# A recurrent block with a gated layer on one core: new engine orders, six hid chunks on VectorE, more warm-ups

**Profile.** The page is one execution under the profiler, slowest core; times in us unless marked ns, Lnnn a source line. Parts: engine busy times, 40 slices in busy tenths (PEclk is TensorE's granted clock), DMA queues, the critical chain, the costliest instruction groups (busy, mean ns, idle before and its releaser), DMA issues.

```text
span 109.8 us, 1609 instructions
## 1 busy us (share of the span) xinstructions
PE 99.6 (91%) x332; PEld 55.8 (51%) x332; DVE 99.4 (91%) x204; ACT 93.4 (85%) x155; POOL 67.1 (61%) x102
## 2 busy tenths in 40 slices
PE   4889899999699999999999999999989999999710
PEld 4867445564246374447554554764424555436400
DVE  1779999998699999998999899999999999999850
ACT  3543869999979999999999999999998999999600
POOL 3049999968747799999698769584644125500000
PEclk9999999999999999999999999999999999999996
DMA  2999300000000000000024000000000020002344
GB/s 75 293 308 290 90 0 0 0 6 0 3 0 3 0 0 0 0 0 0 0 66 128 0 6 0 0 0 3 0 0 0 0 96 3 0 0 96 101 143 147
DMA packets 9450, 5.09 MB, mean 46 GB/s; under 512 B 480, under 2 KB 9184, under 8 KB 9440
## 3 DMA queue, kind: packets, MB, share of 16 engines
q1 hardware_dynamic: 8752, 4.72, 15.0%
q10 hardware_dynamic: 688, 0.27, 0.9%
HBM read 2.89 MB, written 2.10 MB: 45 GB/s over the span
## 4 chain that ended last, share of the span: by engine, by line
PE 51%; issue 15%; POOL 12%; DVE 7%; ACT 6%; DMA 4%; DVEq 1%; POOLq 0%; ACTq 0%
PE bank L627 11%; PE bank L677 10%; PE bank L658 5%; PE bank L665 5%; PE bank L648 4%; POOL xn L358 4%; PE bank L650 4%; PE bank L649 4%; PE bank L640 3%; PE bank L612 3%; DMA x_sb<-x 2%; POOL xT_lo L380 2%; DMA block_out<-res 2%; POOL gap_max L414 2%; PE bank L686 2%
## 5 line engine op out<-in xcount | busy, mean ns | idle before, releaser
L677 PE MATMUL bank<-hid,w_c 128*128 128x512 f32 x64 | 30.8, 593 | 0.3 <-ACT hid L513 0.3
L627 PE MATMUL bank<-mixed,w_in 128*128 128x512 f32 x48 | 24.0, 599 | 1.1 <-POOL mixed L398 1.1
L513 ACT ACTIVATE hid<-bank,vec 128x512 f32<-128x512 f32 x28 | 18.8, 684 | 2.7 <-PE bank L640 1.7
L677 PEld LDWEIGHTS bank<-hid,w_c 128*128 128x128 f32 x64 | 11.9, 189 | 12.6 <-issue 11.6
L783 DVE SCALAR_TENSOR_TENSOR mixed<-step_x,vec,bank 128x511 f32<-128x511 f32 x24 | 17.3, 736 | 0.0
L648 PE MATMUL bank<-xT_hi,w_hi 128*128 128x512 f32 x28 | 15.7, 560 | 0.0
L358 POOL TENSOR_SCALAR xn<-x_sb,neg_mean,rstd 128x128 f32<-128x128 f32 x28 | 14.1, 519 | 0.1
L627 PEld LDWEIGHTS bank<-mixed,w_in 128*128 128x128 f32 x48 | 8.3, 189 | 9.3 <-issue 8.2
L422 POOL TENSOR_TENSOR dv<-v_sb 128x512 f32<-128x512 f32 x8 | 8.9, 1108 | 6.2 <-ACT v_sb L566 6.2
L822 DVE TENSOR_TENSOR_SCAN dev<-keep,dv 128x512 f32<-128x512 f32 x8 | 11.5, 1437 | 0.6 <-issue 0.3
L650 PE MATMUL bank<-xT_lo,w_hi 128*128 128x512 f32 x28 | 11.1, 395 | 0.0
(11 more groups left out here) (72 smaller groups left out, 205.2 us busy)
## 6 DMA issues: line engine op xcount, KB each, us to landing
x_sb<-x SPq DMA_DIRECT2D x7, 256.0 KB, 5.5
block_out<-res SPq DMA_DIRECT2D x7, 256.0 KB, 2.3
w_in<-w SPq DMA_DIRECT2D x2, 256.0 KB, 4.1
w_in<-squares SPq DMA_DIRECT2D x1, 256.0 KB, 4.3
x_sb<-x SPq DMA_DIRECT2D x1, 128.0 KB, 2.6
x_sb<-x ACTq DMA_DIRECT2D x1, 128.0 KB, 2.9
block_out<-res SPq DMA_DIRECT2D x1, 128.0 KB, 2.1
block_out<-res ACTq DMA_DIRECT2D x1, 128.0 KB, 2.4
```

What stands on the lines that cost most here:

```text
L513: act.activation(hid[b % 2][:, f, :], ps(f"up{f}", b)[:, :], ACT.Relu, bias=vec[:, B1_COLUMN + f:B1_COLUMN + f + 1]).then_inc(done["act", ...
L627: pe.matmul(ps(name, b)[:, :], w_in[:, which, :], mixed[b % 2][:, which, :], start=True, stop=True).then_inc(done["pe", name], 1)
L677: pe.matmul(ps("z", b)[:, :], w2_c[:, f, :], hid[b % 2][:, f, :], start=False, stop=chunks_of(b)[-1] == f"z{f}", skip_group_check=True).th ...
```

**Starting point.**

| | us |
|---|---|
| time, median of 2 runs | 112.76 (112.73 to 112.80) |
| the profiled execution, own time | 111.64 |
| its span in the profile | 109.8 |
| TensorE busy | 99.6 (91%) |
| VectorE busy | 99.4 (91%) |
| ScalarE busy | 93.4 (85%) |
| GpSimd busy | 67.1 (61%) |
| mean granted TensorE clock | 0.991 |

**Computes.**

```python
xn = _layernorm(x)                                   # (8, 512, 128)
# recurrence: mixed inputs, then a scan over the 512 steps
k_in = xn * mk + shifted * (1 - mk)                  # the same for v, r
k, v, r = k_in @ Wk, v_in @ Wv, sigmoid(r_in @ Wr)
max_st = maximum(mx + td, ck)
num, den = e1s * num + e2s * cv, e1s * den + e2s
out = (e1 * num + e2 * cv) / (e1 * den + e2)
s = (r * out) @ Wo
# gate
h = relu(xn @ w1[0] + b1[0]); z = xn + h @ w2[0] + b2[0]
g = silu(_layernorm(z) * gamma + beta)
block_out = x + s * g
```

**Patch.** All four engines get a new order, and the banks a new succession (cut below). Two more hidden chunks go from ScalarE to VectorE (six in place of four), ScalarE's list has seven pairs of table loads (`ln_exp`, `silu_set`) in place of six, and on GpSimd the steps are placed elsewhere against VectorE's `dev`. At the end of VectorE's list `res:5` now stands behind `res:6` and both halves of `prod:7`. TensorE does 8 warm-up products in place of 7, one between the two halves of the first transposes, and 4 in place of 2 behind them.

```diff
--- before.py
+++ after.py
@@ -10,8 +10,9 @@
 LN_EPS = 1e-5
 MX_START = -1e38
 FP32_MAX = 3.4028234e38
-WARM_UP = 7
-KEEP_WARM = 2
+WARM_UP = 8
+KEEP_WARM_BETWEEN = 1
+KEEP_WARM = 4
 LN_EXP_TABLES = "natural_log_exp_and_others"
 SILU_TABLES = "silu_and_others"
 
@@ -20,54 +21,54 @@
 SQUARES = ["k", "v", "r", "o"]
 
 
-GROUPS = {1: [1], 2: [2, 3], 4: [4, 5, 6, 7]}
+GROUPS = {0: [0], 1: [1], 2: [2, 3], 4: [4, 5, 6, 7]}
 
 
 PROGRAM = {
     "pe": """
-        b2m T.a:0 T.b:0 up3.a:0 up2.a:0 up0.a:0 up3.b:0 up1.a:0 up1.b:0 up0.b:0 up2.b:0 T:1 k:0 v:0
-        z2:0 k:1 up3:1 up2:1 z0:0 T:2 z3:0 up1:1 up0:1 z3:1 z2:1 up0:2 z1:0 up3:2 z0:1 z1:1 r:0
-        up1:2 k:2 v:1 z3:2 var:1 var:0 z1:2 T:3 up2:2 z0:2 r:1 v:2 z2:2 up0:3 up3:3 up2:3 r:2 T:4
-        up1:3 k:3 z2:3 z0:3 z1:3 var:2 s:0 z3:3 up3:4 k:4 T:5 up0:4 up2:4 var:3 s:1 back:0 v:3 up1:4
-        back:1 z3:4 z0:4 v:4 s:2 up2:5 z1:4 z2:4 r:3 T:6 up1:5 r:4 z2:5 k:5 var:4 up3:5 up0:5 T:7
-        up1:6 v:5 up0:6 up2:6 s:3 up3:6 r:5 k:6 z1:5 z0:5 z3:5 k:7 z3:6 var:5 z1:6 z0:6 z2:6 v:6
-        back:2 var:6 up1:7 up2:7 up3:7 v:7 s:4 z2:7 up0:7 r:6 r:7 z1:7 z3:7 z0:7 back:3 s:5 var.b:7
-        var.a:7 back:4 s:6 s.b:7 back:5 s.a:7 back:6 back.a:7 back.b:7
+        T.a:0 T.b:0 b2m up1.a:0 up3.a:0 up0.a:0 up2.a:0 up0.b:0 up3.b:0 up2.b:0 up1.b:0 k:0 v:0 T:1
+        z0:0 z1:0 k:1 up1:1 up3:1 up0:1 z3:0 T:2 up2:1 z2:0 z3:1 r:0 z0:1 z2:1 var:0 z1:1 v:1 up1:2
+        k:2 up0:2 z1:2 up2:2 up3:2 T:3 z0:2 var:1 z2:2 v:2 r:1 up1:3 up0:3 z3:2 up2:3 up3:3 k:3 z1:3
+        T:4 z0:3 z3:3 z2:3 r:2 s:0 var:2 var:3 k:4 up1:4 up2:4 s:1 back:0 T:5 up0:4 z1:4 up3:4 v:3
+        v:4 up1:5 z2:4 r:3 z0:4 back:1 z1:5 z3:4 up3:5 k:5 T:6 up2:5 r:4 z3:5 var:4 s:2 z2:5 up0:5
+        T:7 v:5 up1:6 z0:5 up2:6 k:6 up0:6 z1:6 up3:6 r:5 z2:6 k:7 var:5 s:3 z0:6 z3:6 up0:7 v:6
+        var:6 up1:7 back:2 v:7 s:4 z0:7 up3:7 r:7 r:6 up2:7 z1:7 z3:7 z2:7 back:3 s:5 var.b:7
+        var.a:7 back:4 s:6 back:5 s.a:7 back:6 s.b:7 back.a:7 back.b:7
     """,
     "act": """
-        ln_exp ve.a:0 rs.a:0 neg_td ve.b:0 rs.b:0 w1_hi xT.a:0 xT.b:0 wo ve:1 rs:1 hid0:0 xT:1
-        xT_hi:1 hid2:0 v_sb:0 ve:2 rs:2 hid3:0 hid1:0 hid3:1 hid2:1 e_keep:0 xT:2 e_new:0 e_keep:1
-        e_new:1 hid1:1 ln_den:0 hid0:1 ln_den:1 silu_set th_g:0 hid3:2 hid0:2 th_a:0 th_g:1 th_a:1
-        sq:1 sq:0 th_r:0 hid1:2 v_sb:1 ln_exp ln_var:1 ln_var:0 e_new:2 e_keep:2 xT:3 hid2:2 rstd2:1
-        rstd2:0 ve:4 rs:4 ln_den:2 silu_set th_r:1 v_sb:2 hid3:3 th_g:2 hid2:3 silu:0 hid1:3 th_a:2
-        xT:4 th_r:2 sq:2 silu:1 ln_exp ln_var:2 rstd2:2 sq:3 e_keep:3 e_new:3 hid3:4 hid0:4 xT:5
-        hid2:4 ln_var:3 e_keep:4 e_new:4 ln_den:3 v_sb:3 hid1:4 rstd2:3 ln_den:4 silu_set th_g:3
-        silu:2 v_sb:4 hid2:5 th_a:3 th_g:4 silu:3 th_r:3 xT:6 th_a:4 hid1:5 sq:4 th_r:4 ln_exp
-        ln_var:4 hid3:5 rstd2:4 xT:7 hid0:5 e_new:5 e_keep:5 hid0:6 v_sb:5 hid2:6 ln_den:5 silu_set
-        th_g:5 silu:4 hid3:6 th_r:5 th_a:5 sq:5 ln_exp e_new:6 e_keep:6 ln_var:5 rstd2:5 e_keep:7
-        sq:6 ln_den:6 e_new:7 v_sb:6 ln_var:6 rstd2:6 ln_den:7 hid2:7 silu_set th_g:6 v_sb:7 th_a:6
-        th_g:7 silu:5 hid0:7 th_a:7 th_r:7 silu:6 th_r:6 sq.a:7 sq.b:7 ln_exp ln_var.b:7 ln_var.a:7
-        rstd2.b:7 rstd2.a:7 silu_set silu.a:7 silu.b:7
+        ln_exp ve.a:0 rs.a:0 ve.b:0 rs.b:0 xT.a:0 xT.b:0 neg_td w1_hi wo ve:1 rs:1 hid2:0 hid0:0
+        hid1:0 xT:1 xT_hi:1 ve:2 rs:2 hid3:0 v_sb:0 e_new:0 e_keep:0 hid3:1 hid1:1 hid0:1 ln_den:0
+        e_new:1 xT:2 e_keep:1 silu_set th_g:0 sq:0 th_a:0 ln_exp ln_var:0 rstd2:0 sq:1 ln_den:1
+        v_sb:1 silu_set th_r:0 hid0:2 th_g:1 hid2:2 th_a:1 xT:3 hid3:2 ln_exp e_keep:2 e_new:2
+        ln_var:1 rstd2:1 v_sb:2 ve:4 ln_den:2 hid1:3 rs:4 hid0:3 silu_set th_g:2 hid2:3 sq:2 xT:4
+        th_r:1 th_a:2 silu:0 sq:3 silu:1 th_r:2 ln_exp ln_var:2 ln_var:3 rstd2:2 rstd2:3 hid1:4
+        hid2:4 e_keep:3 e_new:3 xT:5 e_keep:4 e_new:4 hid0:4 ln_den:3 v_sb:3 ln_den:4 silu_set
+        th_g:3 hid1:5 v_sb:4 th_g:4 th_a:3 th_r:3 silu:2 silu:3 hid3:5 th_a:4 xT:6 sq:4 hid2:5
+        th_r:4 ln_exp ln_var:4 e_new:5 e_keep:5 rstd2:4 hid0:5 xT:7 ln_den:5 v_sb:5 hid1:6 silu_set
+        th_g:5 hid2:6 hid0:6 sq:5 th_a:5 hid3:6 th_r:5 silu:4 ln_exp e_keep:6 ln_var:5 e_new:6
+        rstd2:5 e_new:7 sq:6 ln_den:6 e_keep:7 v_sb:6 ln_var:6 hid1:7 rstd2:6 ln_den:7 silu_set
+        th_g:6 v_sb:7 th_a:6 th_g:7 silu:5 th_a:7 hid2:7 silu:6 th_r:6 th_r:7 sq.a:7 sq.b:7 ln_exp
+        ln_var.b:7 ln_var.a:7 rstd2.b:7 rstd2.a:7 silu_set silu.a:7 silu.b:7
     """,
     "dve": """
-        bn.a:0 aggr1.a:0 bn.b:0 aggr1.b:0 norm1.a:0 norm1.b:0 cols bn:1 aggr1:1 d:0 w2_sum inv:0
-        ink:0 bn:3 bn:2 inr:0 aggr1:3 aggr1:2 ink:1 mx:0 inv:1 gap:0 mx:1 gap:1 inr:1 bn:5 den:0
-        den:1 rel:0 bn:7 ink:2 rel:1 inv:2 aggr1:7 dev:0 adev:0 wkv:0 inr:2 mx:2 gated:0 gap:2 bn:4
-        dev:1 bn:6 adev:1 aggr1:5 aggr1:4 aggr1:6 den:2 zn:1 wkv:1 zn:0 hid0:3 rel:2 gated:1 ink:3
-        inv:3 inr:3 dev:2 mx:3 adev:2 gap:3 wkv:2 ink:4 inv:4 gated:2 zn:2 prod:0 mx:4 gap:4 den:3
-        inr:4 prod:1 res:0 den:4 res:1 rel:3 zn:3 ink:5 inv:5 rel:4 dev:3 prod:2 adev:3 wkv:3 inr:5
-        dev:4 gated:3 adev:4 wkv:4 mx:5 gated:4 gap:5 inv:6 zn:4 hid1:6 ink:6 den:5 prod:3 inr:6
-        rel:5 ink:7 mx:6 dev:5 gap:6 adev:5 mx:7 gap:7 wkv:5 den:6 gated:5 zn:5 inv:7 res:2 den:7
-        hid1:7 rel:6 inr:7 zn:6 rel:7 prod:4 hid3:7 dev:6 adev:6 dev:7 wkv:6 adev:7 wkv:7 gated:6
-        res:3 prod:5 gated:7 res:4 zn.b:7 zn.a:7 prod:6 res:5 prod.a:7 prod.b:7 res:6 res.a:7
-        res.b:7
+        bn.a:0 aggr1.a:0 bn.b:0 aggr1.b:0 norm1.a:0 norm1.b:0 d:0 cols ink:0 bn:1 aggr1:1 bn:3 inv:0
+        w2_sum aggr1:3 bn:2 inr:0 mx:0 aggr1:2 ink:1 gap:0 inv:1 mx:1 gap:1 den:0 inr:1 bn:7 rel:0
+        hid2:1 bn:6 den:1 inv:2 inr:2 dev:0 ink:2 adev:0 zn:0 wkv:0 aggr1:7 hid1:2 rel:1 mx:2
+        gated:0 gap:2 bn:5 dev:1 bn:4 adev:1 aggr1:6 wkv:1 aggr1:4 aggr1:5 den:2 zn:1 ink:3 inv:3
+        inr:3 rel:2 hid3:3 mx:3 dev:2 gap:3 gated:1 adev:2 ink:4 wkv:2 prod:0 inv:4 gated:2 inr:4
+        mx:4 zn:2 gap:4 prod:1 zn:3 den:3 res:0 den:4 rel:3 hid3:4 ink:5 rel:4 inv:5 inr:5 dev:3
+        res:1 adev:3 wkv:3 gated:3 dev:4 mx:5 adev:4 gap:5 wkv:4 inv:6 gated:4 prod:2 den:5 zn:4
+        ink:6 rel:5 inr:6 ink:7 mx:6 dev:5 gap:6 adev:5 inv:7 wkv:5 mx:7 gap:7 gated:5 prod:3 den:6
+        zn:5 inr:7 hid0:7 den:7 rel:6 res:2 zn:6 prod:4 rel:7 hid3:7 dev:6 adev:6 dev:7 wkv:6 adev:7
+        gated:6 wkv:7 res:3 prod:5 gated:7 res:4 prod:6 zn.a:7 zn.b:7 res:6 prod.a:7 prod.b:7 res:5
+        res.a:7 res.b:7
     """,
     "pool": """
-        w1_lo nm:1 norm1:1 fix:0 w2_c d:1 fix:1 nm:2 xT_lo:1 norm1:2 gmax:0 gmin:0 gmax:1 gmin:1
-        xT_hi:2 xT_lo:2 d:2 dv:0 keep:0 norm1:3 fix:2 keep:1 dv:1 gmin:2 gmax:2 xT_hi:3 xT_lo:3 d:3
-        nm:4 fix:3 norm1:4 dv:2 keep:2 norm1:5 d:4 xT_hi:4 fix:4 xT_lo:4 gmin:3 gmax:3 norm1:6
-        gmax:4 gmin:4 norm1:7 d:5 xT_hi:5 xT_lo:5 dv:3 keep:3 dv:4 keep:4 fix:5 xT_hi:6 xT_lo:6 d:6
-        fix:6 gmin:5 gmax:5 xT_hi:7 d:7 dv:5 fix:7 keep:5 xT_lo:7 gmin:6 gmax:6 gmin:7 gmax:7 dv:6
+        fix:0 w1_lo nm:1 norm1:1 w2_c d:1 fix:1 xT_lo:1 gmin:0 gmax:0 nm:2 norm1:2 gmin:1 gmax:1
+        dv:0 xT_hi:2 d:2 fix:2 keep:0 xT_lo:2 norm1:3 dv:1 keep:1 gmin:2 gmax:2 xT_hi:3 xT_lo:3 d:3
+        nm:4 fix:3 dv:2 norm1:4 keep:2 d:4 xT_hi:4 gmax:3 fix:4 gmin:3 xT_lo:4 norm1:5 norm1:6
+        gmax:4 gmin:4 xT_hi:5 xT_lo:5 d:5 dv:3 keep:3 dv:4 fix:5 keep:4 norm1:7 d:6 xT_hi:6 fix:6
+        gmin:5 gmax:5 xT_lo:6 d:7 dv:5 keep:5 fix:7 gmax:6 xT_hi:7 gmin:6 xT_lo:7 gmin:7 gmax:7 dv:6
         keep:6 dv:7 keep:7
     """,
 }
...
@@ -460,7 +461,7 @@
 
             def row_variance(b, half=""):
                 rows = rows_of(b, half)
-                if half == "a":
+                if b == 0 and half != "b":
                     act.wait_ge(prep["consts"], 2)
                 after(act, "aggr1", b if half else last_rows(b), half)
                 act.activation(ve1[:, rows], mv1[:, rows, 1], ACT.Ln, bias=eps[:, :]).then_inc(done["act", "ve"], 1)
@@ -612,7 +613,9 @@
                     ins = pe.matmul(ps("z", b)[:, j * P:(j + 1) * P], xn[b % 2][:, j, :], ident[:, :], start=j == 0,
                                     stop=False, is_transpose=True, skip_group_check=True)
                 ins.then_inc(done["pe", "T"], 1)
-                if half == "b":
+                if half == "a":
+                    keep_warm(KEEP_WARM_BETWEEN)
+                elif b == 0:
                     keep_warm(KEEP_WARM)
 
             def projection(name):
```

More of the change, by code:

```diff
@@ L77 @@
 BANKS = """
[L78 to L85, removed]
+z:0 k:2 var:2 up2:4 up0:4 up1:5 back:1 up3:5 up2:5 var:4 up0:5 up1:6 k:6 var.a:7 s.a:7 back.a:7
+b2m up2:0 up1:1 z:2 z:5 up1:7 s:4 r:6
+up1:0 k:1 r:1 s:0 k:4 s:2 v:5 s:3 v:6 back:3 s:6 back:6
+up3:0 up3:1 up2:1 var:0 v:1 up1:3 up3:3 z:4 up2:6 up3:6 k:7 var.b:7
+up0:0 z:1 up2:3 r:2 up1:4 back:0 v:4 up0:6 r:5 up0:7 back:2 r:7 back:5
```

(3 more changed lines are left out.)

**Estimate beforehand.** The prediction took VectorE to set the pace, busy 99.4 us of a 109.8 us span. It summed 112.76 - 0.3 (body) + 3.2 (tail) = 115.7 us and predicted 115.6 us, range 113.2 to 117.3.

**Outcome.** Slower: a run takes 1.2% more time than it did.

The changed kernel takes 113.50 us, median of 11 runs, where the kernel before takes 112.55 us, median of 10 runs taken beside it. The ratio is 1.0124, 95% interval 1.0083 to 1.0164: slower by 1.2%, about 1.4 us. The ratio compares fast runs alone, without one slow run of the kernel before (113.01 us), and so is not the ratio of the two medians. The profiled execution took 113.13 us with a span of 111.3 us (before: 109.8).

A forecast was written before the change was run, and what follows sets the result against it.

The forecast's parts named there:

- The path at the end: VectorE's tail: block 6's addition waits for store 4, block 7's for the later-issued store 5, adding 2.8 to 3.6 us.
- What a store costs: VectorE's tail: a store was put at about 2.8 to 3.6 us, from two stretches between additions in the kernel before.
- the prediction's own sum: From res:4's end to res:7: 2.8 to 3.6, plus 0.68 + 0.66 + 0.68, plus 2.76, giving 7.6 to 8.4 us.
- From the last addition to the end: Behind res:7: no term of its own; the tail's added 2.8 to 3.6 us was put on the path setting the end.
- The body: VectorE and ScalarE ahead of the tail: dev gain, hid chunks and table loads together put at -0.3 us.
- Keeping GpSimd apart from dev: VectorE's eight dev scans, 11.5 us in all, against 1.21 us each with GpSimd idle: worth at most 1.8 us.
- The two hid chunks: VectorE's body: two more hid chunks at 739 ns put 1.5 us back on VectorE.
- The prediction's way to the other side: Body gains dev's full 1.8 us and fills VectorE's waits, ScalarE hides table loads, mostly paying for the tail: 113.3 us.
- The warm-ups: TensorE's extra warm-up products: said to act little, since the granted clock was already 0.991.

**Why the prediction was right in direction and wrong in size.**

The forecast was 115.6 us, some 2.8 us more than the kernel before; measured were 113.50, about 1.4 us more. "Slower by over 2%" had a chance of 0.63, "within 2%", where the result fell, 0.33.

The main cause of the slowdown is the tail: res:5 was moved behind res:6 and prod:7, so store 5 is issued late and the last addition, which needs its buffer, waits for it. Moving res:5 back ahead of prod:7, with all else of the change kept, brought the ratio to the kernel before from 1.0124 to 0.9988; the late order put into the kernel before, with nothing else changed, gave 1.0168.

**The path at the end: right.** The prediction said that the addition of block 6 now waits for store 4 first, that res:5 and so store 5 come only after it, and that the addition of block 7 then waits for store 5. The timeline after shows just these two waits, 1.02 and 2.46 us. With a buffer for each block, so that no addition waits for a store, the loss went away too (ratio 0.9998).

**What a store costs: the step that failed.** The prediction put a store at "about 2.8 to 3.6 us", from two stretches of the kernel before, and so the stretch from the end of res:4 to the last addition at 7.6 to 8.4 us. It was 6.81. From the end of one addition to the next that waits on its store it took 2.40 us (101.27 to 103.67) and 2.46 us (105.62 to 108.08). The page before had the figure: 2.3 us median from issue to landing over seven stores:

```profile
block_out<-res SPq DMA_DIRECT2D x7, 256.0 KB, 2.3
```

The upper figure, 3.58 us, came from one late store, the longest of that kernel (3.46 us to landing; in the changed kernel the same store took 2.28). Of the lower one, 2.76 us, the store itself took 2.29. With 2.40 and 2.46 the prediction's own sum gives 2.40 + 0.68 + 0.66 + 0.68 + 2.46 = 6.88, which is 2.1 us more than 4.74; measured were 2.07 where the prediction's sum had 3.2.

**From the last addition to the end: a term put at nothing without a reason.** The prediction let the end move as far as the last addition. From its end to the end of the span passed 2.94 us before (106.86 to 109.8) and 2.46 after (108.84 to 111.3): the halves landed in 1.8 and 2.0 us, not 2.1 and 2.4. That gives 0.5 back. After, the last stores stood farther apart; before, an instruction load (0.59 us from 106.81) also ran beside the halves, and after none did. Which of the two it was is not shown. So the profile reads +2.07 in the tail, -0.48 behind it, +0.28 in the body and -0.37 from an input that landed sooner: 1.5 us of span, as measured.

**The body: small, as forecast, but of the other sign and not by the terms named.** Forecast was -0.3 us; in the profile VectorE took 0.28 us more from its first statistics to the end of block 4's addition (98.26 against 97.98). Keeping GpSimd apart from dev was put at up to 1.8 us; the eight scans went from 11.5 to 11.2 us. Of the two scans that were held long before (2.10 and 1.90 us), one is now free at 1.23, one is still held (1.99), and the first scan, 1.23 before, is newly held (1.95). The two hid chunks cost the 1.4 us that they should. What paid for most of them is that VectorE lost its gaps: it was idle for 1.46 us between 24 and 60 us before and for none after. With block 5's addition put back, the changed kernel is level with the kernel before (0.9988, interval 0.9947 to 1.0029), so body, warm-ups and table loads together move about half a per cent at most. The prediction's way to the other side, 113.3 us, comes near the measured time only by luck: it wanted 1.8 us back from dev, which gave 0.3, and a tail as dear as forecast, which cost 2.07 and not 3.2.

**The warm-ups: no effect on the clock to be seen**, as said: TensorE's granted clock (1.00 is 2.4 GHz) is 1.00 up to 103 us in both kernels. Its last product ended near 104.6 us before and 105.6 after, and only behind that, with TensorE idle, did the clock fall to its lower level, 1.2 GHz: the mean is 0.84 from 103 to 110 us before and 0.73 from 103 to 112 after. The means of 0.991 and 0.981 over the span come from this end alone, and it touches no product.

**What to carry to other kernels.**

Where the last results leave through a pair of buffers, follow the pair as a chain: the write of block n needs the landing of store n - 2, so the last-but-two result belongs as early as it can be had, and a late one puts one more whole store (here 2.3 us from issue to landing) on the path. Price such a wait with the median landing of the page, not with the longest stretch between two instructions, look at what else the DMA engines did in a long one, and ask what the last stores do when they come closer together: with the waits taken away altogether VectorE was done 3.4 us sooner and the time fell by only 1.4. And a scan made 0.74 us shorter on VectorE gained nothing here, as the GpSimd instruction that was moved for it was awaited by TensorE, which is full too.

**What the runs showed of the hardware.**

A scan on VectorE with both inputs in SBUF and a GpSimd instruction that reads SBUF did not share: the later one stood until the earlier had ended. The dev scan took 1.21 us alone. Where it began 0.41 us after GpSimd's xT_lo had begun (25.90 against 25.49), it ended 1.09 us after xT_lo had (27.85 against 26.76), and so took 1.95 us; where it came second to dv, near 92.6 us, it took 1.99. The other way round, with the scan first, it was GpSimd that stood: keep took 1.41 us beside a dev scan and 0.62 elsewhere, and norm1's four parts, begun beside the first scan, took 2.65 us, and 1.75 where no scan ran. The scans whose second input is in PSUM (mx, den) kept to 1.21 us throughout, at the means of 1211 and 1210 ns.

The Trainium skill, on its page "SBUF — State Buffer", sections "Who interferes with whom" and "Summary: rules for kernel authors", states this as a lock: a VectorE instruction with two SBUF inputs contends with a GpSimd instruction that reads SBUF, the one that issues first holds the shared ports for its whole length, and the other "fully blocks". The traces here agree, with 1.95 us in place of 1.21 once xT_lo came first. With xT_lo and norm1 exchanged on GpSimd the scan was free (1.21 us), and norm1 was held about as long as without the exchange (2.73 us against 2.65). So the exchange put no new hold on GpSimd; what it cost was that xT_lo ended at 29.94 us, not 26.76, and TensorE waited for it.

Stores of 256 KB landed after different times. Of the 20 that went out behind 99 us in the kernel before, the changed one, and the changed one with res:5 put back, with a res buffer for each block, or with xT_lo moved, 13 took 2.28 to 2.35 us. Store 4 of the kernel before took 3.46 us; an instruction load of 16 KB (1.46 us from 101.85) ran beside it. In the changed kernel the load of that size began at 92.51, 8.8 us before store 4 went out, and the store took 2.28. Store 5 took 2.94 us in the changed kernel with res:5 put back, where a load of 8 KB (0.63 us from 104.30) ran beside it and store 6 followed 1.3 us later. The DMA views from 100 to 110 us (queue, kind: packets, MB, share of 16 engines; then issues, KB each, median us to landing), before:

```profile
q8 instruction: 1, 0.02, 0.9%
...
block_out<-res SPq DMA_DIRECT2D x3, 256.0 KB, 2.8
```

and after, where no line of q8 stands:

```profile
block_out<-res SPq DMA_DIRECT2D x3, 256.0 KB, 2.3
```

That the loads made the stores late is not shown: no run moved a load alone.
